# Bias product of the experts as one fp32r product over 96 stacked rows, with the low part of x on GpSimd

### Which function is being tuned?

```python
def ffn(x, gamma, beta, Wr, br, W1, b1, W2, b2):       # x: layernorm(h)
    xn = (x - mu) * rsqrt(var + EPS) * gamma + beta
    logits = einsum('bsd,de->bse', xn, Wr) + br
    top_vals, top_idx = top_k(logits, 2)
    w = softmax(top_vals)
    w_full = einsum('bsk,bske->bse', w, one_hot(top_idx, E))
    for e in range(E):                                 # E = 8, D = 64, H = 128
        h = gelu(einsum('bsd,dh->bsh', xn, W1[e]) + b1[e], approximate=False)
        y_e = einsum('bsh,hd->bsd', h, W2[e]) + b2[e]
        y = y + y_e * w_full[..., e, None]
    return y
# h = h + ffn(layernorm(h), ...)
```

### What was edited?

The transposed weights and `b2` are split into a high and a low fp32r part. The weights are written three times side by side, so that one transpose gives 96 rows; ScalarE's copy rounds them all to fp32r, and VectorE overwrites the middle 32 rows with the rest that the rounding left. `b2` is loaded three times, rounded, and its last 32 rows are replaced by their rest. One fp32r product over 96 rows then adds high x high, low x high and high x low. The low part of x moves from VectorE to the end of GpSimd's step. The bias product moves from the end of TensorE's step to ahead of the next step's second layer. On GpSimd the output bias goes ahead of the centring and the halved gap ahead of the squares; on ScalarE the tanh goes ahead of the fourth GELU and the copy of the weights behind the last; on VectorE two sums over the experts and the variance move by some places.

```diff
+        b2_diag = sb("b2_diag", [3 * GB * E, GB * C])
+        b2_part = sb("b2_part", [3 * GB * E, GB * C], F32R)
+        wfull = ring("wfull", [T, 3, GB, E])
+        wT = ring("wT", [3 * GB * E, T], F32R)
+        FFN_LOADED = 16 * (11 + 3 * GB)
...
@@ GpSimd @@
+            def x_low(g, r):
+                pool.wait_ge(b_xT, g + 1)
+                pool.wait_ge(b_xhi, g + 1)
+                ge(pool, bpe_l1, 4 * (g - 1))
+                pool.tensor_tensor(xlo[r][:], xT[r][:], xhi[r][:].bitcast(F32), ALU.subtract).then_inc(b_xs, 1)
...
-                pool.tensor_tensor(wfull[r][:], hmul[r][:], hot2[r][:], ALU.add).then_inc(b_w, 1)
+                pool.tensor_tensor(wfull[r][:], hmul[r][:].unsqueeze(1).broadcast_to([T, 3, GB, E]),
+                                   hot2[r][:].unsqueeze(1).broadcast_to([T, 3, GB, E]), ALU.add).then_inc(b_w, 1)
...
                 if live(k - 1):
                     inverse_deviation(k - 1, opp)
+                if live(k + 2):
+                    add_output_bias(k + 2)
                 if live(k):
                     centre(k, par)
+                if live(k - 2):
+                    half_gap(k - 2, par)
+                if live(k):
                     squares(k, par)
                 if live(k - 2):
-                    half_gap(k - 2, par)
                     first_weight(k - 2, par)
                     hot_difference(k - 2, par)
-                if live(k + 2):
-                    add_output_bias(k + 2)
-                if live(k - 2):
                     spread_weight(k - 2, par)
                     all_weights(k - 2, par)
+                if live(k - 1):
+                    x_low(k - 1, opp)
@@ TensorE @@
-                pe.transpose(Wb[0:GB * E, 256:256 + T], wfull[r][:], ident[:]).then_inc(bpe_wT, 1)
+                pe.transpose(Wb[0:3 * GB * E, 256:256 + T], wfull[r][:], ident[:]).then_inc(bpe_wT, 1)
...
-                pe.wait_ge(b_wT, g + 1)
-                pe.matmul(Wb[:, 0:GB * C], wT[r][:], b2_diag[:], start=True, stop=True).then_inc(bpe_yb, 1)
+                pe.wait_ge(b_wlow, g + 1)
+                pe.matmul(Wb[:, 0:GB * C], wT[r][:], b2_part[:], start=True, stop=True).then_inc(bpe_yb, 1)
...
                     first_layer(k - 2, 1, par)
                 if live(k - 3):
+                    weigh_biases(k - 3, opp)
                     second_layer(k - 3, 0, opp)
...
                     second_layer(k - 3, 3, opp)
-                if live(k - 2):
-                    weigh_biases(k - 2, par)
@@ ScalarE @@
-            for b in range(GB):
-                act.dma_start(b2_diag[b * E:b * E + E, b * C:b * C + C], b2).then_inc(s_ld_ffn, 16)
+            for part in range(3):
+                for b in range(GB):
+                    row = (part * GB + b) * E
+                    act.dma_start(b2_diag[row:row + E, b * C:b * C + C], b2).then_inc(s_ld_ffn, 16)
...
-                act.copy(wT[r][:], Wb[0:GB * E, 256:256 + T]).then_inc(b_wT, 1)
+                act.copy(wT[r][:], Wb[0:3 * GB * E, 256:256 + T]).then_inc(b_wT, 1)
...
                     activate(k - 2, 2, par)
+                    squash_gap(k - 2, par)
                     activate(k - 2, 3, par)
-                    squash_gap(k - 2, par)
...
                     activate(k - 2, 5, par)
-                    take_weights(k - 2, par)
                     activate(k - 2, 6, par)
                     activate(k - 2, 7, par)
+                    take_weights(k - 2, par)
@@ VectorE @@
-            def x_low(g, r):
...
+            def weights_low(g, r):
+                mid = slice(GB * E, 2 * GB * E)
+                dve.wait_ge(b_wT, g + 1)
+                dve.tensor_tensor(wT[r][mid], Wb[mid, 256:256 + T], wT[r][mid].bitcast(F32), ALU.subtract).then_inc(b_wlow, 1)
...
+                low = slice(2 * GB * E, 3 * GB * E)
+                dve.tensor_copy(b2_part[:], b2_diag[:]).then_inc(s_b2_part, 1)
+                dve.wait_ge(s_b2_part, 1)
+                dve.tensor_tensor(b2_part[low], b2_diag[low], b2_part[low].bitcast(F32), ALU.subtract).then_inc(s_b2_part, 1)
...
                     route_rest(k - 2, par)
+                if live(k - 3):
+                    weights_low(k - 3, opp)
...
-                if live(k - 3):
-                    mix_sum(k - 3, 0, opp)
                 if live(k + 1):
                     ln_sum(k + 1, opp)
                 if live(k):
                     ln_square_sum(k, par)
                 if live(k - 3):
                     mix(k - 3, 1, opp)
+                    mix_sum(k - 3, 0, opp)
                 if live(k - 1):
                     route_logits(k - 1, opp)
-                    x_low(k - 1, opp)
                     route_top(k - 1, opp)
+                if live(k - 3):
+                    mix_sum(k - 3, 1, opp)
+                if live(k - 1):
+                    route_equal(k - 1, opp)
                 if live(k):
                     ln_variance(k, par)
-                if live(k - 1):
-                    route_equal(k - 1, opp)
-                if live(k - 3):
-                    mix_sum(k - 3, 1, opp)
                 if live(k - 1):
                     route_rank(k - 1, opp)
```

More of the change, by code:

```diff
@@ L123, in build_program @@
         w2_sb = sb("w2_sb", [H, E, C])
-        b2_diag = sb("b2_diag", [GB * E, GB * C])
+        b2_diag = sb("b2_diag", [3 * GB * E, GB * C])
+        b2_part = sb("b2_part", [3 * GB * E, GB * C], F32R)
         wr_diag = sb("wr_diag", [128, 2 * E])
@@ L182, in build_program @@
         hmul = ring("hmul", [T, GB, E])
-        wfull = ring("wfull", [T, GB, E])
-        wT = ring("wT", [GB * E, T])
+        wfull = ring("wfull", [T, 3, GB, E])
+        wT = ring("wT", [3 * GB * E, T], F32R)
         hT = ring("hT", [H, E, GT])
@@ L230, in build_program @@
         s_heads2 = sem("a_heads2")
-        b_whalf = sem("b_whalf")
+        b_whalf, b_wlow, s_b2_part = sem("b_whalf"), sem("b_wlow"), sem("b2_part")
         s_store = [sem("store_a"), sem("store_b")]
@@ L240, in build_program @@
         HALVES = (0, 64)
-        FFN_LOADED = 16 * (11 + GB)
+        FFN_LOADED = 16 * (11 + 3 * GB)
         L, Y, Dp, Lg, Wb = (S[0], S[1], PT[0], PT[1]), O, M[1], M[0], M[1]
@@ L548, in logits @@
                     pe.wait_ge(s_w1, 2)
+                    pe.wait_ge(s_b2_part, 2)
                 pe.wait_ge(b_xT, g + 1)
@@ L991, in mix @@
                 dve.tensor_tensor(prod[r][:, b, :, 0:E], Y[q][:].rearrange("p (c e) -> p c e", e=E),
-                                  wfull[r][:, b, :].unsqueeze(1).broadcast_to([T, C, E]), ALU.mult).then_inc(b_prod, 1)
+                                  wfull[r][:, 0, b, :].unsqueeze(1).broadcast_to([T, C, E]), ALU.mult).then_inc(b_prod, 1)
             def mix_sum(g, b, r):
```

### Where does the old version spend its time?

One profiled execution on the slowest core, in us unless ns is written; L12 is line 12 of the kernel. 1 busy time (PEld: TensorE's weight loads), 2 busy tenths in 40 slices (PEclk: granted clock), 3 DMA queues, 4 the chain that ended last, 5 costly groups with the idle time before them and its releaser, 6 DMA issues.

```text
span 702.7 us, 28260 instructions
## 1 busy us (share of the span) xinstructions
PE 652.0 (93%) x9473; PEld 498.9 (71%) x9473; DVE 595.0 (85%) x1983; ACT 494.6 (70%) x1187; POOL 289.7 (41%) x571
## 2 busy tenths in 40 slices
PE   1689999999999999999998599999999999999996
PEld 0557777677776777767776477877778778777875
DVE  3477888888888888888875559999999999999997
ACT  0068888878888788887888557776666677666672
POOL 1344534434344343443436534444444444444420
PEclk9999999999999999999999769999999999999999
DMA  5211111111111111111100000000000000000001
GB/s 114 72 43 42 43 37 47 47 37 41 37 47 44 39 42 37 46 42 40 29 3 1 1 2 18 15 15 15 15 14 9 15 15 15 15 15 15 16 18 25
DMA packets 45410, 20.77 MB, mean 30 GB/s; under 512 B 40610, under 2 KB 41250, under 8 KB 45378
## 3 DMA queue, kind: packets, MB, share of 16 engines
q1 hardware_dynamic: 42914, 19.67, 11.0%
q10 hardware_dynamic: 2416, 0.55, 0.4%
q0 software_dynamic: 48, 0.13, 0.1%
HBM read 16.05 MB, written 4.29 MB: 29 GB/s over the span
## 4 chain that ended last, share of the span: by engine, by line
PE 70%; issue 9%; DVE 9%; ACT 5%; POOL 4%; DMA 1%; SPq 1%; DVEq 1%; ACTq 0%; POOLq 0%
PE psO L666 17%; PE psS L655 8%; PE psT L515 8%; PE psS L506 7%; PE psT L655 6%; PE psO L528 5%; PE psM L596 5%; ACT prob L741 4%; DVE xn L1111 3%; PE psM L679 3%; PE psM L540 3%; PE psM L552 2%; DVE nmax L910 2%; PE psM L576 2%; PE psM L585 2%
## 5 line engine op out<-in xcount | busy, mean ns | idle before, releaser
L741 ACT ACTIVATE prob<-psS,nmax 128x128 f32<-128x128 f32 x512 | 139.5, 383 | 20.3 <-DVE nmax L910 20.2
L666 PEld LDWEIGHTS psO<-w_sb,hT 128*64 128x64 f32 x4096 | 126.0, 139 | 16.5 <-issue 11.2
L666 PE MATMUL psO<-w_sb,hT 128*64 128x64 f32 x4096 | 134.8, 225 | 0.8 <-DVE prod L991 0.8
L813 ACT ACTIVATE hT<-psS,b_sb 128x512 f32<-128x512 f32 x128 | 81.0, 687 | 66.2 <-PE psS L655 66.0
L910 DVE TENSOR_REDUCE nmax<-psS 128x4 f32<-128x512 f32 x128 | 86.4, 677 | 19.4 <-PE psS L506 19.4
L528 PE MATMUL psO<-u,probT 128*64 128x65 f32 x2048 | 88.1, 228 | 11.0 <-ACT probT L749 5.5
L528 PEld LDWEIGHTS psO<-u,probT 128*64 128x64 f32 x2048 | 71.6, 138 | 33.9 <-issue 20.1
L1001 DVE TENSOR_REDUCE yout<-prod 128x64 f32<-128x576 f32 x128 | 95.3, 746 | 0.1
L991 DVE TENSOR_TENSOR prod<-psO,wfull 128x512 f32<-128x512 f32 x128 | 87.6, 685 | 3.2 <-PE psO L666 3.2
L749 ACT COPY probT<-psT 128x512 f32<-128x512 f32 x128 | 78.2, 611 | 16.1 <-PE psT L515 15.9
L515 PE MATMUL psT<-ident,prob 128*128 128x128 f32 x512 | 77.2, 283 | 6.2 <-ACT prob L741 3.0
(11 more groups left out here) (141 smaller groups left out, 1222.8 us busy)
## 6 DMA issues: line engine op xcount, KB each, us to landing
ids<-x_ids SPq DMA_DIRECT2D x32, 256.0 KB, 3.1
pe_rows<-table SPq DMA_DIRECT2D x128, 48.0 KB, 1.7
out<-yout SPq DMA_DIRECT2D x32, 128.0 KB, 2.0
qkv<-w_qkv SPq DMA_DIRECT2D x2, 192.0 KB, 3.6
w_f<-w ACTq DMA_DIRECT2D x2, 128.0 KB
w_sb<-w ACTq DMA_DIRECT2D x1, 256.0 KB
table<-emb_tab SPq DMA_DIRECT2D x1, 96.0 KB, 3.9
x_int<-x_ids SPq DMA_DIRECT2D x1, 64.0 KB, 1.9
```

The source lines that it names most:

```text
L666: last = pe.matmul(Y[b % 2][t:t + 64].rearrange("p (c e) -> p e c", e=E)[:, e, :], hT[r][:, e, tok + t:tok + t + 64], w2_sb[:, e, :], star ...
L741: last = act.activation(prob[q][:, 2 * p + r, :], S[r][:, (2 * q + p) * T:(2 * q + p + 1) * T], ACT.Exp, bias=nmax[r][:, q, p:p + 1])
L813: act.activation(hT[r][:, e, :], L[e % 4][:], ACT.Gelu, bias=b1_sb[:, e:e + 1]).then_inc(b_gelu, 1)
```

### How fast was the old version?

| what | value |
|---|---|
| time, median of three runs | 703.59 us |
| profiled execution, its own time | 704.46 us |
| its span | 702.7 us |
| busy in the span: TensorE / VectorE / ScalarE / GpSimd | 652.0 / 595.0 / 494.6 / 289.7 us |
| busy from 500 to 540 us, within the expert sweep | 40.00 / 39.73 / 27.42 / 17.73 us |
| granted TensorE clock from 500 to 540 us | 1.00 |
| bias product (L679), two records each, in 430 to 680 us | 19.1 us for 55 records |
| low part of x on VectorE (L1042) in 430 to 680 us | 18.7 us for 27 |

### What happened to the run time?

Run time went up by 2.8%.

The changed kernel takes 724.32 us (median of four runs, 722.22 to 724.98) where the kernel before took 704.19 us beside it: a ratio of 1.0285, 95% interval 1.0252 to 1.0318. It is slower by 20 us. The profiled execution took 724.98 us, its span is 723.2 us.

The account below looks back on a forecast made before the run. TensorE and VectorE, both full at about 9.1 us a step, were to bound the kernel; about 0.4 us in each of some 28 steps is 11 us, less 1 us for the start and some waits: 693 us, range 688.5 to 699.

Parts of the forecast that it names:

- mostly keeps dependent small operations apart: Reordering of the engines' operations in the expert steps: said to separate dependent small operations, with no gain or cost counted.
- GpSimd off the path: Low part of x on GpSimd: about 1.5 us, GpSimd busy 17.73 of 40 us, result needed over a microsecond later.
- VectorE to about 8.7 us: VectorE's expert step: from 9.09 us, losing 0.61 for x's low part, giving back about 0.2 for the new subtraction.
- TensorE to about 8.7 us: TensorE's expert step: from 9.11 us, as the bias product falls from 0.62 to about 0.12, or 0.2 with its start.
- The strongest way to slower: Waits for the bias product's weights and GpSimd's subtraction: 0.5 us a step against 0.4 gained, about 707 us; slower 0.06.
- The start: Ramp before the sweep: eight extra small loads and two splits cost at most 1 us.

### Why was the prediction wrong?

The forecast was 693 us; the change takes 724 us where the kernel before takes 704. A step below is the distance from one logits addition on VectorE to the next in the expert sweep: 9.10 us before, 9.93 us after the change.

**The main cause: VectorE is held by GpSimd.** The prediction said that the reordering "mostly keeps dependent small operations apart" and that it counted "nothing for it". This is the step that failed most. Three of VectorE's small routing operations on 128x32 (the first hot, the rest, the second rank) each read two tensors from SBUF. Where the hot or the rest operation starts a few hundredths of a us behind a GpSimd operation on 128x256 that reads SBUF, it lasts until that operation ends: 0.62 to 0.77 us instead of 0.19. The second rank does so in 17 of 26 steps. In the expert sweep the three took 16.0 us before and 35.4 us after, and the 19.4 us between are nearly all of the measured loss of 20 us. With one input of each moved to PSUM, every engine's order kept, the kernel took 705.1 us; with GpSimd's order of before put back alone, 704.1 us.

The Trainium skill has this rule on its page "SBUF — State Buffer", section "Who interferes with whom": a VectorE instruction with two SBUF inputs contends with a GpSimd instruction that reads SBUF, and the one that comes second is blocked until the first is done. The trace agrees for the hot operation: begun 0.06 us ahead of GpSimd's addition it took 0.19 us, begun 0.02 us behind it 0.77 us. For the second rank it agrees only in part, and the measurement decides: begun 0.02 to 0.05 us behind the squares it was held in 17 steps, but in 9 it kept its 0.19 us and the squares took 0.67 us instead of 0.61.

**Why the starts met.** Behind the variance the change left two ways of almost the same length. On VectorE the first rank, a product, the first best and the mean stand between it and the hot operation: 506.20 to 507.46, 1.26 us. On GpSimd the inverse deviation follows the variance after 0.24 us and takes 1.03 us, and the addition of the output bias comes at once behind it: 1.24 us after the variance's start. Before, a sum of 0.66 us stood in VectorE's way as well, and GpSimd went on with the centring, which waits for VectorE's mean and so starts behind the hot operation. GpSimd's new order alone, on the kernel before, cost nothing (703.95 us); with VectorE's variance back directly behind the first top operation, and the sum behind it again, the changed kernel took 711.6 us. The rest operation is met by the centring and the second rank by the squares.

**GpSimd off the path.** The low part of x was put at 1.5 us on GpSimd and off the path; it takes 1.28 us, and no wait of TensorE names it. That held. What failed is the view that an engine with half its time free takes nothing from VectorE.

**VectorE to about 8.7 us.** This failed as well, apart from the holds. With all three gone, by GpSimd's order of before, the step was 9.20 us (704.1 us in all) against 9.10 before. The 0.61 us of the low part of x went, but the subtraction on the transposed weights, an estimate of 0.2 us for which the prediction named no row, takes 0.32 us, stands 0.14 us late behind the rest operation, the base sum starts 0.10 us later, and with the low part of x gone the first top operation stands directly behind the logits that it needs and starts 0.12 us later. The gain was given back in the places around it. With the subtraction left out as well, the kernel took 691.9 us: VectorE's work was what held it. That this is close to the forecast of 693 us does not bear the forecast out, as that kernel leaves out the low part of the weights.

**TensorE to about 8.7 us.** Nearly right in size: where TensorE sets the pace, with GpSimd's order of before and VectorE's subtraction left out, its step is 8.83 us. The bias product fell from 0.62 to 0.32 us, not to 0.2, and the wider transpose takes about 0.18 us instead of 0.13.

**The strongest way to slower.** The prediction named the waits on the way of the weights. TensorE did come to wait 0.7 to 0.9 us for the low part of the weights, but as a sign and not as a cause: with the bias product moved behind the first part of the second layer that wait was gone and the kernel took 717.2 us, and the 7 us came from the second rank, whose hold went away with the shift.

**The start.** At most 1 us was right: with eight more loads and two splits ScalarE's first copy starts at 32.69 us instead of 32.56.

Left open: why the base sum starts 0.10 us later while the subtraction is there. From the gap operation's start to the base sum's it is 0.18 to 0.19 us in the five kernels with the subtraction and 0.07 to 0.08 us in the three without it. After the subtraction, which reads partitions 32 to 63 of PSUM, the base sum is VectorE's next operation to read PSUM; whether that is why, no run tested. Open too is which of VectorE and GpSimd gives way when both start within a few hundredths of a us.

### What carries over to other kernels?

Before work is moved to GpSimd or reordered on it, go through VectorE's operations that read two tensors from SBUF and see in the timeline which GpSimd operation each would fall under; the price is up to GpSimd's remaining time, however small the VectorE operation is. A record of an operation that is longer than that of its like is the sign: compare mean durations by group in both profiles before looking at waits, and read what it costs from one start to the next. And where two engines are full, price what the moved work leaves behind: the gap that it had filled between a result and its reader opens again.

### What did the runs show of the hardware?

A hold, in which a VectorE operation lasts until a GpSimd operation beside it ends, shows as a longer record on VectorE and not as idle time: VectorE was busy for 39.01 of 40 us while its three held operations took 2.2 times what they had taken before. Nor is the longer record the price: with GpSimd's new order alone on the kernel before, VectorE's mean took 0.26 us instead of 0.16, but the next operation started only 0.02 us later behind it.

An operation with one SBUF input can be held too. VectorE's mean, a multiplication of 128x4 by a constant from SBUF to SBUF, took 351 ns where GpSimd's addition ran beside it, in the changed kernel with the variance put back, and 160 ns in the changed kernel itself. The page "SBUF — State Buffer" of the Trainium skill, section "Who interferes with whom", counts `tensor_scalar`, which this operation is, among those that can enter a mode in which they contend with GpSimd, where their operands meet its conditions.

Not every GpSimd operation holds. The inverse deviation is 1.02 us long on GpSimd and reads SBUF, and in the kernel before the first rank, with two SBUF inputs, begins 0.64 us into it (511.08 in 510.44 to 511.46) and takes 0.18 us, as in all 25 steps read:

```profile
511.08 0.18 DVE L947 TENSOR_TENSOR rank<-eq,descend 128x32 f32<-128x32 f32 x1
```

The inverse deviation has four elements in each partition where the operations that hold have 256 or more; whether that is the reason was not tested.
